# Six stages on one core: normal forms, a last turning and weight issues each moved to another engine

### What does this kernel compute?

```python
def _layernorm(x, axis=-1, eps=1e-05):
    m = jnp.mean(x, axis=axis, keepdims=True)
    v = jnp.var(x, axis=axis, keepdims=True)
    return (x - m) / jnp.sqrt(v + eps)
...
x = x + 0.5 * _L0_ffn_ref(_layernorm(x, axis=-1), ...)
x = x + _L0_attn_ref(_layernorm(x, axis=-1), ...)
x = x + 0.5 * _L0_ffn_ref(_layernorm(x, axis=-1), ...)
x = x + 0.5 * _L1_ffn_ref(_layernorm(x, axis=-1), ...)   # routed
x = x + _L1_attn_ref(_layernorm(x, axis=-1), ...)
x = x + 0.5 * _L1_ffn_ref(_layernorm(x, axis=-1), ...)   # routed
```

```python
h1 = jnp.einsum('th,efh->tef', xt, w1)
h3 = jnp.einsum('th,efh->tef', xt, w3)
act = jax.nn.silu(h1) * h3
expert_out = jnp.einsum('tef,ehf->teh', act, w2)
y = jnp.einsum('te,teh->th', w_full, expert_out)
```

### Which lines change?

Three things move. The normal forms behind the two low-rank feed-forwards (stages 1 and 3) are written by ScalarE as `Identity(x * rs + bias)`; GpSimd makes the bias, `-mean * rs`, with two more operations per tile. In the last step of a routed stage VectorE turns only the first half of the activation; TensorE turns the second half into PSUM bank 6, in the middle of the `down` of the step before, and ScalarE copies it. The down weights and tails of the routed stages are issued by ScalarE, which also reads the expert numbers for them, behind its two silus of each step; SyncE keeps the up weights.

```diff
--- before.py
+++ after.py
@@ -88,6 +88,7 @@
         RS = sb("RS", [P, NT])
         VE = sb("VE", [P, NT])
         MH = sb("MH", [P, NT])
+        BIAS = sb("BIAS", [P, 2, NT])
         iota8 = small[:, 0:8]
         bu1 = small[:, 35:36]
         halved = sb("halved", [P, 3])
@@ -469,6 +470,15 @@
 
         BEHIND = [3, 3, 3, 3, 2, 2]
 
+        def by_act(k):
+
+            return k in (1, 3)
+
+        def act_normal(eng, k, i):
+            eng.wait_ge(s_rstd, NT * k + i + 1)
+            eng.activation(HS[k][0][:, i, :], X[:, i, :], ACT.Identity, bias=BIAS[:, 1, i:i + 1],
+                           scale=RS[:, i:i + 1]).then_inc(s_h, 1)
+
         def dve_front(eng, link, k, update):
 
 
@@ -482,7 +492,7 @@
                 if n == NT and k == 5:
                     eng.wait_ge(s_stat, NT * k + n)
                     eng.bn_aggr(MV[:, n - 1, :], STAT[:, n - 1, :]).then_inc(s_moments, 1)
-                if 0 <= n - lag < NT:
+                if 0 <= n - lag < NT and not by_act(k):
                     i = n - lag
                     eng.wait_ge(s_rstd, NT * k + i + 1)
                     eng.tensor_scalar(HS[k][0][:, i, :], X[:, i, :], MV[:, i, 0:1], RS[:, i:i + 1],
@@ -566,6 +576,11 @@
             for j in tiles or range(0, NT, n):
                 eng.wait_ge(s_moments, NT * k + j + n)
                 link(eng.tensor_scalar(VE[:, j:j + n], MV[:, j:j + n, 1], EPS, None, ALU.add))
+                if by_act(k):
+                    eng.tensor_scalar(BIAS[:, 0, j:j + n], MV[:, j:j + n, 0], -1.0, None, ALU.mult)
+                    link(eng.tensor_tensor(RS[:, j:j + n], VE[:, j:j + n], MH[:, j:j + n], ALU.pow))
+                    eng.tensor_tensor(BIAS[:, 1, j:j + n], BIAS[:, 0, j:j + n], RS[:, j:j + n], ALU.mult).then_inc(s_rstd, n)
+                    continue
                 eng.tensor_tensor(RS[:, j:j + n], VE[:, j:j + n], MH[:, j:j + n], ALU.pow).then_inc(s_rstd, n)
 
         def top_bank(k, i):
@@ -738,8 +753,11 @@
             eng.activation(GT, UN, ACT.Tanh, bias=gbias, scale=gw1).then_inc(S("s_gt"), 1)
             weigh(1)
             turned(1)
-            for i in range(NT):
-                act_front(eng, k + 1, i)
+            for n in range(NT + 1):
+                if n < NT:
+                    act_normal(eng, k + 1, n)
+                if n >= 1:
+                    act_front(eng, k + 1, n - 1)
 
         def dve_ffn0(eng, link, k, f):
             link(eng.tensor_tensor(VH, RS[:], RS[:], ALU.mult))
@@ -976,6 +994,29 @@
 
             eng.dma_start(W2B[p % QUAD][last_rows(p, j)], A["w2b"][e].rearrange("e p d -> p (e d)")).then_inc(w2b_in[p % 2], 16)
 
+        def experts(eng, p):
+
+            found = []
+            for j in range(NSTR):
+                q = j * NSTEP + p
+                x = eng.value_load(EBX[q:q + 1, 0:1], min_val=0, max_val=2 * NE - 1)
+                found.append((bass.ds(x % NE, 1), x >= NE))
+            return found
+
+        def act_down_in(eng, f, p, now):
+
+            for half in range(2):
+                if p == 0:
+                    eng.wait_ge(w2_in[half], N2 * (LOADS * f + 1))
+                else:
+                    eng.wait_ge(S(("m_w2f", "m_w2")[half]), NSTEP * f + p)
+                for j in range(NSTR):
+                    down_in(eng, j, half, *now[j])
+            if p >= QUAD:
+                eng.wait_ge(S("m_y"), NSTEP * f + y_done(p - QUAD))
+            for j in range(NSTR):
+                tail_in(eng, p, j, now[j][0])
+
         def guess(j):
 
             return slice(2 * j, 2 * j + 1)
@@ -998,43 +1039,24 @@
             guess_in(eng, f, last)
 
             eng.wait_ge(S("s_eb"), f + 1)
-            late = None
-            for p in range(NSTEP + 1):
-                if p < NSTEP:
-                    now = []
+            for p in range(NSTEP):
+                now = experts(eng, p)
+                for c in range(C):
+                    if p == 0:
+                        eng.wait_ge(w13_in[c], N13 * (LOADS * f + 1))
+                    else:
+                        done = NSTEP * f + p - 1
+                        if c < C - 1:
+                            eng.wait_ge(S("m_wf"), (C - 1) * done + c + 1)
+                        else:
+                            eng.wait_ge(S("m_h"), 2 * done + 2)
                     for j in range(NSTR):
-                        q = j * NSTEP + p
-                        x = eng.value_load(EBX[q:q + 1, 0:1], min_val=0, max_val=2 * NE - 1)
-                        now.append((bass.ds(x % NE, 1), x >= NE))
-                    for c in range(C):
-                        if p == 0:
-                            eng.wait_ge(w13_in[c], N13 * (LOADS * f + 1))
-                        else:
-                            done = NSTEP * f + p - 1
-                            if c < C - 1:
-                                eng.wait_ge(S("m_wf"), (C - 1) * done + c + 1)
-                            else:
-                                eng.wait_ge(S("m_h"), 2 * done + 2)
-                        for j in range(NSTR):
-                            up_in(eng, j, c, *now[j])
-                if p == NSTEP and f == 0:
-                    eng.wait_ge(S("m_h"), 2 * NSTEP)
-                    eng.dma_start(WRAW[:, 1], A["wqkv"][:, 1]).then_inc(S("s_wraw1"), 16)
-                if p >= 1:
-                    q = p - 1
-                    for half in range(2):
-                        if q == 0:
-                            eng.wait_ge(w2_in[half], N2 * (LOADS * f + 1))
-                        else:
-                            eng.wait_ge(S(("m_w2f", "m_w2")[half]), NSTEP * f + q)
-                        for j in range(NSTR):
-                            down_in(eng, j, half, *late[j])
-                    if q >= QUAD:
-                        eng.wait_ge(S("m_y"), NSTEP * f + y_done(q - QUAD))
-                    for j in range(NSTR):
-                        tail_in(eng, q, j, late[j][0])
-                late = now
+                        up_in(eng, j, c, *now[j])
             if f == 0:
+                eng.wait_ge(S("m_h"), 2 * NSTEP)
+                eng.dma_start(WRAW[:, 1], A["wqkv"][:, 1]).then_inc(S("s_wraw1"), 16)
+                eng.wait_ge(S("m_w2"), NSTEP - 1)
+                eng.wait_ge(S("m_y"), NSTEP - 2)
                 sp_attn1_weights(eng)
             for u in range(2):
                 eng.wait_ge(y_out[u], 8 * NSTEP * (f + 1))
@@ -1133,6 +1155,13 @@
                     if c < C - 1:
                         mm.then_inc(S("m_wf"), 1)
 
+            def turn_last(f):
+                eng.wait_ge(S("m_act"), 2 * NSTEP * (f + 1))
+                eng.wait_ge(S("m_yc"), NSTEP * (f + 1) - 3)
+                for c in range(FC // 2, FC):
+                    tr = eng.transpose(PS[:, 6, (c - FC // 2) * P:(c - FC // 2 + 1) * P], AC[:, c * P:(c + 1) * P], ident[:])
+                tr.then_inc(S("m_last"), 1)
+
             def down(p):
                 G, u = NSTEP * f + p, p % 2
                 eng.wait_ge(S("m_at"), G + 1)
@@ -1148,6 +1177,10 @@
                                         skip_group_check=True)
                     if c == FC // 2 - 1:
                         mm.then_inc(S("m_w2f"), 1)
+                        if p == NSTEP - 2:
+                            turn_last(f)
+                        if p == NSTEP - 1:
+                            eng.wait_ge(S("m_atl"), f + 1)
                 mm.then_inc(S("m_w2"), 1)
                 if y_done(p) > p + 1:
                     return
@@ -1190,6 +1223,10 @@
             eng.wait_ge(S("s_xturn"), f + 1)
             eng.copy(XBT[:, 0], PS[:, 6, :].rearrange("p (c t) -> p c t", c=C)).then_inc(S("m_xfirst"), 1)
 
+            eng.wait_ge(S("s_eb"), f + 1)
+            now = experts(eng, 0)
+            act_down_in(eng, f, 0, now)
+            now = experts(eng, 1)
             for p in range(NSTEP + 1):
                 G = NSTEP * f + p
                 if p < NSTEP:
@@ -1198,6 +1235,15 @@
                         if G > 0:
                             eng.wait_ge(S("m_at"), G)
                         eng.activation(AC[:, hf * FH:(hf + 1) * FH], PS[:, 2 * hf, 0:FH], ACT.Silu).then_inc(S("m_sg"), 1)
+                if p == NSTEP - 1:
+                    eng.wait_ge(S("m_last"), f + 1)
+                    eng.wait_ge(S("m_w2"), G - 1)
+                    eng.copy(ACT_T[:, p % 2, FC // 2:FC, :],
+                             PS[:, 6, 0:FC // 2 * P].rearrange("p (c t) -> p c t", c=FC // 2)).then_inc(S("m_atl"), 1)
+                if 1 <= p < NSTEP:
+                    act_down_in(eng, f, p, now)
+                    if p + 1 < NSTEP:
+                        now = experts(eng, p + 1)
                 if p >= 1 and not grouped(p - 1):
                     ready = (p - 1,)
                 elif p >= QUAD and p % QUAD == 0:
@@ -1309,12 +1355,13 @@
                 eng.wait_ge(S("m_act"), 2 * G + 2)
                 if G >= 2:
                     eng.wait_ge(S("m_w2"), G - 1)
```

(5 more changed lines are left out.)

### What does the profiler show before the change?

How to read it: one execution, slowest core, us unless ns; L and a number is a source line. 1 busy time by engine, 2 the same in 40 slices (tenths; PEclk the granted TensorE clock), 3 DMA queues, 4 the chain that set the end, 5 groups by cost and what they waited for, 6 DMA issues and landing times.

```text
span 1236.9 us, 28932 instructions
## 1 busy us (share of the span) xinstructions
PE 1143.9 (92%) x10314; PEld 505.7 (41%) x10314; DVE 869.3 (70%) x2499; ACT 352.8 (29%) x746; POOL 147.9 (12%) x223
## 2 busy tenths in 40 slices
PE   6899968999999999899899999999879899999992
PEld 3578633443333333444344444444424333333330
DVE  5731586887777774578889999941658677787753
ACT  5444621001010101323076777784110010101010
POOL 3220021001110101344000000000110010101010
PEclk9899989999999999999999999999999999999996
DMA  9100433168723436428604333006831655516566
GB/s 357 63 2 1 158 146 125 35 209 300 250 74 110 150 124 214 178 80 170 163 3 87 53 53 53 2 2 237 349 148 41 242 200 189 194 36 226 175 201 240
DMA packets 63671, 174.38 MB, mean 141 GB/s; under 512 B 9885, under 2 KB 16627, under 8 KB 61351
## 3 DMA queue, kind: packets, MB, share of 16 engines
q1 hardware_dynamic: 55471, 150.60, 37.7%
q0 software_dynamic: 5760, 18.88, 4.3%
q10 hardware_dynamic: 2296, 3.05, 0.7%
HBM read 785.47 MB, written 22.03 MB: 653 GB/s over the span
## 4 chain that ended last, share of the span: by engine, by line
PE 77%; DVE 11%; DMA 5%; issue 2%; ACT 2%; SPq 2%; POOL 1%; POOLq 0%; ACTq 0%; DVEq 0%
PE PS L1127 30%; PE PS L1146 14%; PE PS L1652 6%; PE PS L1639 5%; PE PS L1617 5%; PE PS L841 3%; PE PS L826 2%; PE PS L1679 2%; DVE PS L1775 2%; PE PS L1572 1%; PE PS L606 1%; PE PS L1642 1%; DMA HH<-in_w 1%; DMA arena<-y_scratch 1%; PE PS L1160 1%
## 5 line engine op out<-in xcount | busy, mean ns | idle before, releaser
L1127 PE MATMUL PS<-arena 128*32 128x400 f32 x3456 | 395.9, 501 | 8.0 <-DMA HH<-in_w 4.1
L1127 PE MATMUL PS<-HH,arena 128*32 128x400 f32 x1152 | 395.2, 501 | 0.0
L1127 PEld LDWEIGHTS PS<-arena 128*32 128x32 f32 x3456 | 147.0, 110 | 245.5 <-issue 237.4
L1317 DVE STREAM_TRANSPOSE arena<-arena 32x192 f32<-32x192 f32 x576 | 211.4, 367 | 7.2
L1146 PE MATMUL PS<-arena 128*32 128x512 f32 x1512 | 195.7, 600 | 4.0 <-DVE arena L1317 4.0
L1775 DVE CUSTOM_DVE_ANT_0 PS<-PS,U 128x128 f32<-128x128 f32 (+7 forms) x256 | 186.7, 786 | 17.3 <-PE PS L1617 16.9
L1295 DVE STREAM_TRANSPOSE arena<-arena 32x128 f32<-32x128 f32 x544 | 164.7, 303 | 15.7 <-DMA arena<-h_scratch,RT 7.8
L1722 ACT ACTIVATE arena<-PS 128x512 f32<-128x512 f32 (+3 forms) x384 | 160.1, 512 | 54.9 <-PE PS L1642 48.2
L1200 ACT ACTIVATE arena<-PS 128x400 f32<-128x400 f32 x72 | 36.2, 504 | 421.3 <-PE PS L1127 421.3
L1301 DVE TENSOR_TENSOR arena<-arena,PS 128x400 f32<-128x400 f32 x72 | 40.9, 571 | 126.9 <-ACT arena L1200 126.8
L1127 PEld LDWEIGHTS PS<-HH,arena 128*32 128x32 f32 x1152 | 125.8, 110 | 0.0
(11 more groups left out here) (259 smaller groups left out, 1227.1 us busy)
## 6 DMA issues: line engine op xcount, KB each, us to landing
arena<-in_w SPq DMA_DIRECT2D x456, 800.0 KB
arena<-in_w2a SPq DMA_DIRECT2D x266, 768.0 KB
HH<-in_w SPq DMA_DIRECT2D x152, 800.0 KB
HH<-in_w2a SPq DMA_DIRECT2D x38, 768.0 KB
arena<-split_scratch SPq DMA_DIRECT2D x96, 128.0 KB, 6.6
arena<-y_scratch SPq DMA_DIRECT2D x24, 256.0 KB, 5.6
split_scratch<-arena SPq DMA_DIRECT2D x8, 768.0 KB, 5.1
arena<-in_wqkv SPq DMA_DIRECT2D x3, 1024.0 KB, 6.0
```

Of the source, the lines that this page charges most:

```text
L1127: mm = eng.matmul(PS[SR * j:SR * j + SR, 2 * hf + m, 0:FH], XBT[:, u, c, SR * j:SR * j + SR], W13[j][:, c // 2, m, c % 2, hf * FH:(hf + 1) ...
L1317: tr = eng.transpose(ACT_T[SR * b:SR * b + SR, u, :, rows], src[:, :, SR * b:SR * b + SR])
```

### How fast was the old version?

| | before |
|---|---|
| time of the profiled execution | 1238.7 us |
| its span in the profile | 1236.9 us |
| PE busy | 1143.9 us (92%) |
| DVE busy | 869.3 us (70%) |
| ACT busy | 352.8 us (29%) |
| POOL busy | 147.9 us (12%) |
| chain that ended last | PE 77%, DVE 11%, DMA 5% |

### What did the forecast say?

In each of three places another engine sets the pace or TensorE waits: 6 us (half turning), 4.5 (normal forms) and 1.5 to 2 (down weights) sum to 12; less 2, that gives 1230 us, 1223 to 1237 in 8 of 10 cases.

### Faster or slower?

About level: a run takes 0.45% less time than it did.

| | before | after |
|---|---|---|
| median of seven executions each | 1238.63 us | 1234.05 us |
| lowest, highest | 1235.31, 1240.72 | 1227.97, 1240.31 |
| ratio, 95% interval | | 0.9955 (0.9933 to 0.9976) |

What follows compares the result with a forecast made beforehand.

Steps and rivals of the forecast that it cites:

- the half per cent that was called likely: Whole kernel: faster by over 0.5% with chance 0.74, within 0.5% with 0.19, slower with 0.07.
- the largest term: Last step of both routed stages: half of VectorE's turning moved to TensorE, counted as 3.0 + 3.0 = 6 us.
- The half turning, counted as 6 us: Last step of both routed stages: 1.5 us of standing saved per stage, plus the clock's 1.9 once, perhaps twice; 6 us.
- Half of the 6: Products behind the stand in the last routed steps: 7.06 us at clock 0.76 against 5.2; 1.9 us once, perhaps twice.
- The other 3 us: TensorE's stands for VectorE, 2.0 us in each routed stage's last step: 1.5 us saved per stage.
- The normal forms, counted as 4.5 us: Behind both low-rank feed-forwards: GpSimd becomes the pace at about 1.4 us a tile, from 1.77; 2.2 us, more before routing.
- The down weights, counted as 1.5 to 2 us: Routed stages: up weights no longer queue behind down weights; of TensorE's 4.1 us wait, 1.5 to 2 saved.
- the price on ScalarE: 2 us taken off for result copies behind ScalarE's issues and the next stage's weights starting earlier.
- The strongest rival named ahead: Busy ScalarE delays every fourth step, TensorE stands 1.5 us in eight steps, first up weights delayed: 1243 us; slower given 0.07.
- The tails: End of a routed stage: next stage's weights start a little earlier beside the last tail weights; within the 2 us deduction.

Runs made afterwards that it cites:

- joined kernel: The change itself, all three parts together (normal forms, half turning, down weights on ScalarE), against the kernel before: 1234.05 us against 1238.63, ratio 0.9955.

### Why was the prediction right in direction and range, and too high in its sum?

The change was forecast to save 10 us net of the 1240.33 known then, to 1230 in a range of 1223 to 1237. It took 1234.05 us against 1238.63: faster, inside the range, but less than half of the forecast, and just short of the half per cent that was called likely. That the time fell into the range owes more to the range's 14 us than to the sum, of which the largest term failed. **The main cause of the gain is the normal forms on ScalarE: moved alone they gave 1235.92 against 1239.08 us, a ratio of 0.9974 (0.9956 to 0.9993). Neither of the other two parts shows a gain alone**: the half turning 1.0006 (0.9986 to 1.0027), the down weights 1.0014 (0.9994 to 1.0034). The five kernels with the normal forms on ScalarE came to ratios of 0.9955 to 0.9991, though two of their intervals include 1. The other two parts together, without the normal forms, were not run.

1. *The half turning, counted as 6 us: the step that failed.* VectorE was to turn only half of the last step's activation, so that TensorE no longer stands waiting for it. Half of the 6 was the clock. The profile before showed the last `down` (the products with w2) of both routed stages at a granted clock of 0.76 to 0.79 behind a stand of 2.0 us, and the prediction took the one for the consequence of the other. With only the normal forms moved, the same stand of 2.0 us stood there twice and the clock stayed at 1.00; with only the weights moved it stayed so once more, and fell to 0.79 behind a longer stand of 3.7 us. So the slow clock behind the stand of 2.0 us was there in two of five cases, and those two were both in the one profile that was read; what decides it is not shown. The other 3 us were the stands themselves. With the half turning alone they went, but TensorE then waited for the next thing. Against the kernel with the normal forms alone, which had the stands at full clock, it gained 0.1 us in the first routed stage, where TensorE waited for the rows read back from HBM (the last tail products ended 1.4 us earlier, the first summing began 0.1 us earlier), and 0.3 us in the second, where the last down weights came late (0.9 us of wait).

2. *The normal forms, counted as 4.5 us.* The mechanism was right behind the first low-rank feed-forward: a tile takes 1.46 us instead of 1.77, and GpSimd with its four operations has become the pace, as forecast; ahead of the routing VectorE still sets a part of it. The size was off: alone the part gave 3.2 us by the medians. In the traces the clock takes back part of what is won. Behind the first feed-forward 0.9 us are won and 1.0 lost again, because the first score products then start at a lower clock: 0.50 to 0.63 over four us in all five profiles with this part, 1.00 in two of three without it. The third, at 0.51, loses the same 1.0 us, so the loss is the clock's, but that the part causes it is not shown. Ahead of the routing 2.1 us are won (up to 3.7 in one profile). They stay in three of the five profiles; in the other two, the joined kernel's among them, the first `up` (the products with w1 and w3) behind the routing starts at the lower clock (12.23 us of products at 0.89 instead of 10.95 at 1.00) and the stage takes 1.5 to 1.9 us longer.

3. *The down weights, counted as 1.5 to 2 us.* TensorE's wait for up weights fell from 4.1 us to 2.0 with this part alone, as sized. What was mis-sized is the price on ScalarE, which the prediction put at 2 us together with the early weights of the next stage. In the joined kernel's profile four copies of results stand behind twelve issues at the end of the first routed stage, 6.1 us later than before, and the last step's silus behind the copies, 3.4 us later. With the weights alone on ScalarE, TensorE stood 3.7 us there instead of 2.0, and from the last `up` to the first summing it took 25.5 us against 23.6 before. The strongest rival named ahead was that silus come late at every fourth step and make TensorE stand 1.5 us in each of eight steps. Late they came at several of them, with the weights alone by 4 us already at the sixth step of the first routed stage; but TensorE stood longer for VectorE than before in one step alone, the last of that stage, where no `up` follows to hide it.

4. *The tails*, the last 32 rows of the down weights of a step. The prediction did name them beside the next stage's weights. In the joined kernel TensorE waits 2.1 us for them; with the silus made punctual (two copies ahead of the tails) it waits 3.1, and the time stays at 1235.44. With the attention's weights held back until the tails have landed that wait is gone, and the rows read back come 4.1 us late instead: 1236.57. So in each order tried at this end something that TensorE needs came last. Of moving transfers to another issuing engine the Trainium skill says in "DMA: Bandwidth & Descriptors", section "Issuing engines are not separate DMA queues": transfers of all issuing engines run on the same 16 DMA engines and interleave, and issuing from several saves only the issuer's time. On the time the runs agree: about 30 MB changed queues, and the weights' move alone made nothing faster (1.0014). On a queue of their own the tails still waited: with two copies ahead of them the first of their packets moved 3.6 us behind their first issue, and from 482 to 485 us, when SyncE's queue moved 1.17 MB of the attention's weights, ScalarE's moved nothing; with those weights held back it was 1.0 us.

What stays open: the down weights alone shortened the second routed stage's steps by 4.0 us and lengthened the end of the first by 1.9. Of the 4.0 us 1.5 are the clock's in its first `up`, so by these stretches the part is worth about 0.6 us (an estimate from one profile each), too little for these times to show. Why the normal forms alone gave 3.2 us by the medians, where its one profile gains 1.7 us up to the end of the first routed stage's last `up`, is open too, as is whether the half turning and the weights add 1 us to the normal forms or take one away: both lie inside the intervals.

### What carries over to other kernels?

A slow clock that one profile shows behind a stand (a wait of TensorE) is not yet the stand's price: look for the same stand at full clock, in the same profile or in another, before it is put into a sum. In the same way a stretch that one profile shows shorter is not yet won: look whether the products behind it start at the lower clock. When a wait is removed, look at which transfer was landing during it; here the rows read back and the last weights were barely hidden behind 2 us of standing and took its place. Transfers issued by a compute engine stand in its one order of work: look for what another engine waits for behind them, and look at the last step by itself, where nothing is left to hide a late activation. Putting such work first made it punctual here, but brought no time, since the transfers then came late.

### What did the runs show of the hardware that was not expected?

With all three parts moved and two copies of results put ahead of the tails, four transfers of 64 KB on ScalarE's queue, issued by 483.95 us, made TensorE wait until 489.66, with two loads of a megabyte issued 1.5 and 1.8 us ahead of the first of them on SyncE's queue. A queue of their own did not carry them past: from 482 to 485 us SyncE's queue moved 1.17 MB and theirs nothing, and their first packet moved 3.6 us behind their first issue. With those loads held back it moved 1.0 us behind it, and the tails, issued by 480.27 us, were there when TensorE came to them at 482.81. In the joined kernel, issuing eight conditional halves and four tails and reading expert numbers, with short waits for TensorE between them, kept ScalarE from its copies from 462.56 to 471.81, 9.2 us of a step of 17.1, although six of the eight halves moved no data.
